# Stores ahead of the first stack loads, an earlier clear of the accumulator, and q/k copies ahead of the logarithm in a macaron transformer block

**Profile.** One profiled execution on the slowest core, in us unless ns is written; L12 is line 12 of the kernel. 1 busy time (PEld: TensorE's weight loads), 2 busy tenths in 40 slices (PEclk: granted clock), 3 DMA queues, 4 the chain that ended last, 5 costly groups with the idle time before them and its releaser, 6 DMA issues.

```text
span 2207.6 us, 46106 instructions
## 1 busy us (share of the span) xinstructions
PE 2022.2 (92%) x16760; PEld 1068.2 (48%) x16760; DVE 1605.0 (73%) x1878; ACT 1495.3 (68%) x3202; POOL 926.2 (42%) x864
## 2 busy tenths in 40 slices
PE   7899999999999797999999999878999999999997
PEld 3555555555555342343443434325555555555553
DVE  4787888888788377666666666247878878887884
ACT  4777778777877451665666666647877787778774
POOL 2766666666666120000000000027666666666661
PEclk8999999999999995999999999989999999999999
DMA  4111111111101023010101110011111111111111
GB/s 136 27 25 24 24 24 42 30 35 24 28 20 25 21 94 105 23 45 23 45 25 42 33 35 23 1 36 28 25 24 24 24 44 30 35 27 24 24 25 46
DMA packets 56877, 76.92 MB, mean 35 GB/s; under 512 B 9389, under 2 KB 28673, under 8 KB 56741
## 3 DMA queue, kind: packets, MB, share of 16 engines
q1 hardware_dynamic: 56741, 75.10, 12.8%
HBM read 31.50 MB, written 9.10 MB: 18 GB/s over the span
## 4 chain that ended last, share of the span: by engine, by line
PE 47%; DVE 20%; ACT 18%; issue 11%; POOL 1%; DMA 1%; SPq 1%; DVEq 1%; ACTq 0%; POOLq 0%
PE ps L987 7%; PE psr L950 6%; PE ps L971 6%; ACT pr L1482 5%; DVE psum_e L1094 4%; DVE ss L1116 4%; PE psr L831 4%; PE ps L771 4%; PE ps L721 3%; DVE t L1135 2%; ACT gel L1499 2%; PE psr L785 2%; PE psr L821 2%; ACT L1541 2%; PE psr L801 2%
## 5 line engine op out<-in xcount | busy, mean ns | idle before, releaser
L1310 DVE TENSOR_REDUCE nm<-psr 128x1 f32<-128x640 f32 (+6 forms) x352 | 353.0, 1027 | 142.3 <-PE psr L951 140.9
L1655 POOL TENSOR_TENSOR t<-qkn,rope_n 128x512 f32<-128x512 f32 x256 | 360.3, 1429 | 193.0 <-DVE qkn L1125 193.0
L1642 POOL TENSOR_TENSOR pr<-pr,psum_e 128x512 f32<-128x512 f32 x256 | 260.8, 1040 | 229.2 <-DVE psum_e L1103 229.2
L1482 ACT ACTIVATE pr<-ps,nmax 128x128 f32<-128x128 f32 x1024 | 277.5, 386 | 18.4 <-DVE nmax L1153 18.1
L1470 ACT ACTIVATE prT<-psr 128x512 f32<-128x512 f32 x256 | 139.6, 596 | 195.4 <-PE psr L785 195.4
L1578 ACT ACTIVATE y_in<-ps 128x512 f32<-128x512 f32 x308 | 177.5, 597 | 131.9 <-PE ps L974 111.1
L721 PE MATMUL ps<-wqkv_s,hs 128*128 128x512 f32 x512 | 249.8, 611 | 16.9 <-DVE qkn L1125 8.4
L1661 POOL TENSOR_TENSOR t<-t 128x512 f32<-128x512 f32 x128 | 205.4, 1605 | 123.0 <-DVE t L1135 118.1
L1679 POOL COPY gel<-y_att 128x256 f32<-128x256 f32 x16 | 6.3, 401 | 529.1 <-PE ps L987 529.0
L1578 ACT ACTIVATE t<-ps 128x512 f32<-128x512 f32 (+2 forms) x290 | 144.9, 530 | 113.9 <-PE ps L974 79.5
L1153 DVE TENSOR_REDUCE nmax<-ps 128x8 f32<-128x1024 f32 x128 | 156.2, 1221 | 79.7 <-PE ps L771 79.2
(11 more groups left out here) (190 smaller groups left out, 4081.0 us busy)
## 6 DMA issues: line engine op xcount, KB each, us to landing
vprev<-vown SPq DMA_DIRECT2D x260, 128.0 KB, 2.2
prT<-scratch_q SPq DMA_DIRECT2D x24, 144.0 KB
pr<-scratch_k SPq DMA_DIRECT2D x24, 144.0 KB
wqkv_s<-wqkv SPq DMA_DIRECT2D x4, 768.0 KB, 4.5
qkn<-scratch_q SPq DMA_DIRECT2D x20, 144.0 KB
vown<-scratch_k SPq DMA_DIRECT2D x20, 144.0 KB
oT<-scratch_q SPq DMA_DIRECT2D x20, 144.0 KB
qT<-scratch_k SPq DMA_DIRECT2D x20, 144.0 KB
```

The costliest lines, as they stand in the source:

```text
L1310: dve.tensor_reduce(nm[:, g % 2, heads[0]:heads[0] + len(heads), t], where[:, :, 0:(t + 1) * P] if 2 <= t < 4 else flat, axis=AX, op=ALU.m ...
L1482: last = act.activation(pr[:, u, j, :], ps_s[:, j // 4, (j % 4) * P:(j % 4 + 1) * P], ACT.Exp, bias=nmax[:, u, j:j + 1])
L1642: pool.tensor_tensor(half, half, psum_e[:, b % 2, 1, 4 * h:4 * h + 4].unsqueeze(2).broadcast_to([P, 4, P]), ALU.mult).then_inc(p_norm.sem, 1)
L1655: pool.tensor_tensor(dst, src, tab, ALU.mult).then_inc(t2_done.sem, 1)
```

**Timings so far.**

| what | value |
|---|---|
| time, median of 3 (lowest to highest) | 2212.21 us (2210.66 to 2215.96) |
| the profiled execution, time / span | 2209.51 / 2207.6 us |
| TensorE (PE) busy | 2022.2 us, 92% |
| VectorE (DVE) busy | 1605.0 us, 73% |
| ScalarE (ACT) busy | 1495.3 us, 68% |
| GpSimd (POOL) busy | 926.2 us, 42% |
| mean granted TensorE clock | 0.97 |
| normalisations (L1125, DVE) | 128 of 1220 ns, four a tile; idle before them 67.4 us in all |
| chain of waits, by engine | PE 47%, DVE 20%, ACT 18%, issue 11% |

**Computes.**

```python
# x is (4, 1024, 128); all float32
x = x + 0.5 * ffn(layernorm(x))      # ffn: DEPTH = 2 local layers
x = x + attn(layernorm(x))           # global causal attention, 16 heads of 8
x = x + 0.5 * ffn(layernorm(x))

def _layer(x, ...):                  # local: 8 heads of 64, windows of 64
    q, k, v = split(shift_token(x) @ wqkv)
    q, k = l2norm(q) * qs, l2norm(k) * ksc
    q, k = rotary_xpos(q, k)
    x = x + local_attention(q, k, v) @ wo
    h = layernorm(shift_token(x)) @ w1 + b1
    a, g = split(h)
    return x + (a * gelu(g)) @ w2 + b2

def attn(x, ...):
    q, k, v = x @ Wq.T, x @ Wk.T, x @ Wv.T       # then rope on q and k
    return softmax(causal(q @ k.T / sqrt(8))) @ v @ Wo.T
```

**Change tried.** Three parts. SyncE now issues the stack loads of group 0 one head at a time between the stores of blocks 2 to 5, and those of group 1 after the last store. VectorE clears the accumulator without waiting for the copies of the values and for the third parts of all blocks. In the last slot (`s == 3`) of each local tile, ScalarE copies q and k before the inverse norms instead of after them.

```diff
                 for c in range(GROUP):
-                    (q and k loads of head c, as in load_stack)
+                    load_stack(g, c)
+
+            def load_stack(g, c):
+                head = g * GROUP + c
+                q = scratch_q[head:head + 1, :, :, :].rearrange("o d j t -> (o d j) t").unsqueeze(0)
+                sp.dma_start(qst[g % DEEP][0:9 * GD, c, :], q.broadcast_to([3, 3 * GD, S])).then_inc(st_in[g % DEEP][c], 16)
+                k = scratch_k[head:head + 1, :, :, :].rearrange("o j d t -> (o j d) t").unsqueeze(1)
+                sp.dma_start(kst[g % DEEP][0:9 * GD, c, :], k.broadcast_to([3 * GD, 3, S])).then_inc(st_in[g % DEEP][c], 16)
...
             for n in range(2 * B):
                 store_parts(n)
-                if n in (1, 3):
-                    for k in (n - 1, n):
+                if n == 2:
+                    for k in range(2):
                         sp.wait_ge(gparts_out[k], 64)
-                    load_ones(n // 2)
-                    load_stacks(n // 2)
+                    load_ones(0)
+                if 2 <= n < 2 + GROUP:
+                    load_stack(0, n - 2)
+            for k in range(2, 4):
+                sp.wait_ge(gparts_out[k], 64)
+            load_ones(1)
+            load_stacks(1)
             for k in range(4):
                 sp.wait_ge(gparts_out[k], 128)
...
-            dve.wait_ge(gv_sb, 2 * B)
-            dve.wait_ge(gp3, 2 * B)
             dve.wait_ge(gsum, 2 * B)
             dve.memset(acc[:], 0.0).then_inc(zero_done, 1)
...
-                    if s < 2:
+                    if s != 2:
                         keep_qk(s)
                     if s == 1:
                         keep_outputs(s)
                     inverse_norms(s)
-                    if s >= 2:
+                    if s == 2:
                         keep_qk(s)
```

**Estimate beforehand.** In the local layers no engine was taken as sole limit: a chain of waits passes between engines, through ScalarE and TensorE in each tile's last slot. Sum: 2212 - 24 (tiles) - 6 (projection) = 2182 us, range 2167 to 2205.

**Effect.** The edit saved 0.90% of the run time.

| | before | changed |
|---|---|---|
| median (lowest to highest), us | 2212.78 (2210.66 to 2215.96), 4 runs | 2192.62 (2191.95 to 2194.33), 4 runs |
| ratio, 95% interval | 1 | 0.9910 [0.9894, 0.9926] |
| profiled execution, span, us | 2207.6 | 2190.9 |

The change made the kernel 20.2 us (0.9%) faster. These are lines of the page after: the span, the chain of waits by engine, the product of GpSimd with the sine table (`L1662`, which was L1655), the maxima of the local tiles (`L1162`), VectorE's product with the cosine table (`L1144`) and its sum of the two for q (`L1153`, which was L1144).

A forecast was written before the change was run, and what follows sets the result against it.

The forecast's parts named there:

- That VectorE loses nothing by the late inverse norms, since it idled for the scores anyway.: Last slot of local tiles: normalisation starts 0.5 us late, but VectorE loses nothing because it had idled there for the scores.
- 32 x 0.9 = 29 us at most; I count 24, since part will meet another limit: Last slot of local tiles: copying q and k first passes about 0.9 us to the next of 32 tiles; 24 us counted.
- The 6 us of the projection: Projection: ScalarE's 2.4 us wait for a buffer and VectorE's 3.7 us wait before clearing the accumulator both go.
- land about as early as TensorE needs them: Projection: first-group stack loads still arrive about when TensorE needs them, so the full 6 us is won.
- The clock.: Projection: TensorE's clock, fallen to 0.50 in the gap, may stay up if the gap shortens some 6 us; nothing counted.

**Why the prediction was right, and where its sizes were off.**

The main cause of the 20.2 us is the order of ScalarE's work in the last slot of a local tile: q and k copied while it waits for the sums of squares. With that alone the kernel took 2192.6 us against 2212.1, as much as with the whole change (2192.6). The prediction was 2182 us, from 24 us for this and 6 us for the projection. The direction and the path were right; the size came out near in part by luck, since the reorder was worth more than the prediction allowed at most (some 36 us against 29) and a collision that it did not foresee took 16 us back.

- **That VectorE loses nothing by the late inverse norms, since it idled for the scores anyway.** Right for VectorE's own chain. Counted from the start of the sums of squares, TensorE's work on the scores begins 1.12 us earlier (the prediction had 1.08), the wait for the inverse norms grew by only 0.29 us (it had 0.5), and normalisation, staging and maxima follow each other without a gap. In the execution profiled without the collision described next, the tiles gained 1.24 us each, more than the 0.9 us that the prediction gave them. What adds the rest is not shown.
- **The step that was off in size: "32 x 0.9 = 29 us at most; I count 24, since part will meet another limit".** The tiles gained 0.60 us, not 0.75, and the limit is one that the prediction did not name. VectorE's idle 0.79 us ahead of the maxima was what kept its cosine product, with both inputs in SBUF, off GpSimd's sine products. With the maxima earlier and the normalisation later, the product lies wholly beside the second of them: GpSimd's pair went from 2.61 to 3.65 us, and VectorE then idled 1.17 us for its result. When VectorE's product was exchanged for an instruction of the same length with one SBUF input, the pair took 2.62 us and the kernel 2176.3 us, 16.4 us less than the changed kernel; the same exchange in the kernel before left it at 2212.1 us. So the reorder was worth some 36 us (2212.1 less 2176.3, of which the projection can carry 3.8 us at most), and the collision took back 16.
- **Why the collision costs.** The pair with the product across it was 1.04 us longer; beside the maxima, and beside the copying reduction of 1.21 us, it kept 2.6 us. In the kernel before it was VectorE's product, begun 0.42 us before GpSimd was done, that was stretched, to 1.51 us from 1.22. The Trainium skill, page "SBUF — State Buffer", section "Who interferes with whom", says that a VectorE instruction with two SBUF inputs contends with a GpSimd instruction that reads SBUF, and that `tensor_reduce` never contends on this chip. The same page, section "SBUF: two separate sides", says that whichever of the two starts first keeps the shared ports for its whole length, while the other is blocked. The traces agree on what contends. On the length they agree but for 0.13 us: the later one was stretched by 0.29 us where the two overlapped by 0.42 us.
- **The 6 us of the projection.** The prediction let the stacks of the first group "land about as early as TensorE needs them". They did not: each pair of loads now stands behind a store that waits for its block's third part, the last load was issued at 822.6 us and TensorE waited for it until 828.2, while VectorE's clear was done at 825.9. Of 6 us the stretch from the first cosine product of the projection to the first maximum kept 3.2 in the changed kernel and 2.0 with the projection's parts alone, and in time those parts alone could not be told from nothing (ratio 0.9997 [0.9983, 1.0010]). With the early clear alone, the loads as they were, the stretch gained 4.0 us; with the loads alone 2.6. (Among executions with the same projection it differs by about 1 us.)
- **The clock.** That nothing be counted for TensorE's clock in the projection was right: it fell to 0.50 in the gap as before. The gap was not the shorter one that the prediction considered either: TensorE idled 9.61 us at a stretch, where it had been 6.33 us and, after some scores, 5.15 us more.

What stays open: how much the drained ends of the two local stages and the norm before the second, where the granted clock changes from execution to execution, share in the result. In the profiled execution of the changed kernel they add up to a loss of 3.3 us (-1.6, +4.1 and -5.8), in that with the reorder alone to a gain of 4.9 us. Nor is it shown that the 2 to 3 us of the projection reach the time: the whole change and the reorder alone both took 2192.6 us, and single executions of the kernel before differ by up to 10.7 us (2207.7 to 2218.4).

**What to carry to other kernels.**

An idle gap of one engine can be what keeps it clear of another's work: before closing a gap of VectorE, look at which of its instructions with two SBUF inputs moves over GpSimd's work, and who waits for GpSimd next. Such a collision shows as busy time and not as idle time of the engine that is held, so look for instructions of one line and one size with two lengths (here 1.27 and 2.3 us, in the trace of the kernel before as well). A reorder that fills an engine's idle time ahead of a wait is worth more than its own length suggests when several engines hang on it (0.59 us of idle time filled, 1.24 us a tile won once nothing collided). Removing two waits at one place need not be worth their sum: check which of the remaining inputs comes last, here a load that the same change had put behind the stores.

**What the runs showed of the hardware.**

That the place of one VectorE instruction in time makes a GpSimd instruction 1.04 us longer was not expected. Nor was the spread of TensorE's granted clock between executions in stretches with little work. In the norm before the second local stage the same eight matmuls took 6.10 us in the kernel before and 3.70 us in the changed one, though nothing of the change touches them. These are rows of the chains of waits of the two (start, length, engine, tile, line, count):

```profile
1444.17 6.10 PE ps L684 x8
```

```profile
1433.39 3.70 PE ps L693 x8
```

The windows there (columns: length, busy time of TensorE, its weight loads, VectorE, ScalarE and GpSimd, granted clock, DMA share, GB/s) show 0.64 of full speed in the one, and 1.00 in the other:

```profile
1440.00:1448.00 8.00, 6.08 (x11) 2.48 (x12) 0.99 (x5) 1.21 (x3) 0.00 (x0) 0.64 0.44 138
```

```profile
1430.00:1438.00 8.00, 6.33 (x17) 2.91 (x18) 0.77 (x4) 1.80 (x4) 0.68 (x2) 1.00 0.53 174
```

That is 2.4 us in one place. How much of the spread of the kernel before (19 runs on one chip, 2207.7 to 2218.4 us) comes from such stretches is not shown.
